# Sixteen-head attention in half steps, with projections for all heads placed by DMAs

### What is the reference?

```python
def _L1_attn_ref(x, W_Q, W_K, W_V, W_K_prime, W_O, alpha):   # HEADS = 16, HEAD_DIM = 8
    q, k, v, kp = (_heads(x @ W.T) for W in (W_Q, W_K, W_V, W_K_prime))
    attn = softmax(einsum('bhqd,bhkd->bhqk', q, k) / SCALE)
    attn_p = softmax(einsum('bhqd,bhkd->bhqk', q, kp) / SCALE)
    out = alpha * (attn @ v) + (1.0 - alpha) * (attn_p @ v)
    return out.transpose(0, 2, 1, 3).reshape(B, T, C) @ W_O.T

x = x + _layernorm(L0_attn(_layernorm(x)))
x = x + _layernorm(L0_ffn(_layernorm(x)))          # 16 experts, top 2
x = x + _layernorm(_L1_attn_ref(_layernorm(x)))    # the block that is changed
x = x + _layernorm(L1_ffn(_layernorm(x)))          # two layers of local attention
```

### Which lines change?

Steps are halved by queries: a unit of work is 256 queries and all keys, 8 products for maxima and 8 pairs of 256-column products for exponentials, so the exponentials can stand 9 bodies behind the maxima. Only the first group of heads keeps its own three projections. One projection for each of q, k and k' over all 16 heads is made in bodies 1, 3 and 5; ScalarE writes a rounded and a full copy of it, GpSimd subtracts the one from the other, and DMAs place the rows for the other three groups. The maxima go into row 31 of the one query tile, which the products for maxima leave out. Stirring falls from three products to one in each body ahead of the first exponential, and from two to none in the bodies after the last maximum. The sum of both attentions moves from VectorE to GpSimd for three groups of four.

```diff
-        waug = sb("waug", [P, 3, G, 4, 4, HD])
+        waug = sb("waug", [P, 3, 4, HD, 4])
...
-        q_max = sb("q_max", [P, 2, N], F32R)
-        q_exp = sb("q_exp", [P, 2, N], F32R)
+        qq = sb("qq", [P, 2, N], F32R)
         kk = sb("kk", [P, 2, 2, N], F32R)
+        all_hi = sb("all_hi", [P, 3, N], F32R)
+        all_lo = sb("all_lo", [P, 3, N], F32R)
         v_aug = part(0, T, HEADS, 32, arena=arena2)
-        mx = sb("mx", [P, 2, T, 4])
-        mxT = sb("mxT", [4, 2, N], F32R)
+        mx = sb("mx", [P, 2, 2, 4])
+        mxT = sb("mxT", [4, 2, N // 2], F32R)
...
-        EXP_AFTER = STEP + 5
+        HALF = STEP // 2
+        EXP_AFTER = HALF + 5
         EXPS = STEP * STEPS
-        BODIES = EXPS + EXP_AFTER + 6
-        PROJECT_IN = {}
-        for g in range(1, G):
-            PROJECT_IN |= {16 * g - 10: 3 * g, 16 * g - 3: 3 * g + 1, 16 * g + 4: 3 * g + 2}
+        COPY_OUT = EXP_AFTER + STEP + 3
+        TURN_OUT = COPY_OUT + 1
+        BODIES = TURN_OUT + EXPS - STEP + 2
+        PROJECT_IN = {1: 0, 3: 1, 5: 2}
+        QK_AT = 1
...
+            def fill_rows():
+                sp.wait_ge(s_part, 3)
+                for dst, src in ((kk[3:P:4, 1, :, :], kk[3:P:4, 0, :, :]), (qq[3:P:4, 1, :], qq[3:P:4, 0, :])):
+                    sp.dma_start(dst.bitcast(F32), src.bitcast(F32)).then_inc(s_fill, 16)
+                sp.wait_ge(s_fill, 32)
+            def place_maxima(u):
+                s, h = divmod(u, 2)
                 g, a = divmod(s, 2)
-                sp.wait_ge(s_mT, s + 1)
-                sp.wait_ge(s_qexp[a], 16 * (g + 1))
-                sp.dma_start(q_exp[24 + a:P:32, a, :].bitcast(F32), mxT[:, a, :].bitcast(F32)).then_inc(s_shift[a], 16)
-            def copy_queries(s):
-                g, a = divmod(s, 2)
-                sp.wait_ge(s_part, 3 * g + 2)
-                if g >= 1:
-                    sp.wait_ge(s_exp, 2 * STEP * (s - 1))
-                sp.dma_start(q_exp[:, a, :].bitcast(F32), q_max[:, g % 2, :].bitcast(F32)).then_inc(s_qexp[a], 16)
+                sp.wait_ge(s_mT, u + 1)
+                if u >= 2:
+                    sp.wait_ge(s_exp, STEP * (u - 1))
+                sp.dma_start(query_half(g, h)[31:P:32].bitcast(F32), mxT[:, u % 2, :].bitcast(F32))\
+                    .then_inc(s_shift[u % 2], 16)
+            def place_rows(g, kind, dst, placed):
+                hi, lo = (src[32 * g:32 * g + 32, kind, :].bitcast(F32) for src in (all_hi, all_lo))
+                for r, src in enumerate((hi, lo, hi) if kind else (hi, hi, lo)):
+                    sp.dma_start(dst[r:P:4].bitcast(F32), src).then_inc(placed, 16)
+            def place_qk(g):
+                sp.wait_ge(s_low, 2)
+                if g >= 2:
+                    sp.wait_ge(s_exp, 4 * STEP * (g - 1))
+                place_rows(g, 0, qq[:, g % 2, :], s_qk_in[g % 2])
+                place_rows(g, 1, kk[:, g % 2, 0, :], s_qk_in[g % 2])
+            def place_kp(g):
+                sp.wait_ge(s_low, 3)
+                place_rows(g, 2, kk[:, g % 2, 1, :], s_kp_in[g % 2])
...
-            for g in range(G):
-                copy_queries(2 * g)
-                place_shifts(2 * g)
-                copy_queries(2 * g + 1)
-                place_shifts(2 * g + 1)
+            fill_rows()
+            for u in range(2 * STEPS):
+                place_maxima(u)
+                if u % 4 == QK_AT and u // 4 + 1 < G:
+                    place_qk(u // 4 + 1)
+                if u % 4 == QK_AT + 1 and u // 4 + 1 < G:
+                    place_kp(u // 4 + 1)
...
+            for kind in range(3):
+                pool.wait_ge(s_split, kind + 1)
+                pool.tensor_tensor(all_lo[:, kind, :], all_lo[:, kind, :].bitcast(F32), all_hi[:, kind, :].bitcast(F32),
+                                   ALU.subtract).then_inc(s_low, 1)
...
+            for g in range(G - 1):
+                pool.wait_ge(s_onrm, 2 * g + 2)
+                first, second = (o_nrm[:, i, :, :].rearrange("p (t j) d -> p t (j d)", t=T) for i in range(2))
+                pool.tensor_tensor(att[:, :, 32 * g:32 * g + 32], first, second, ALU.add).then_inc(s_both, 1)
...
-                               bias=(0.0, k_one, kp_one)[KINDS[i % 3]]).then_inc(s_rnd, 1)
-            def shifts(s):
-                act.wait_ge(s_mps, s + 1)
-                if s >= 2:
-                    act.wait_ge(s_shift[s % 2], 16 * (s // 2))
-                act.copy(mxT[:, s % 2, :], ps[0:4, 7, :]).then_inc(s_mT, 1)
-            def exps(e):
-                w, jp = divmod(e, 2)
-                if jp == 0 and w >= 3:
+                act.activation(rnd[:, i % 2, :], ps[:, i, :], ACT.Identity,
+                               bias=k_one if KINDS[i] else 0.0).then_inc(s_rnd, 1)
+            def split(kind):
+                act.wait_ge(s_proj, 3 + kind + 1)
+                act.copy(all_hi[:, kind, :], ps[:, 7, :])
+                act.copy(all_lo[:, kind, :].bitcast(F32), ps[:, 7, :]).then_inc(s_split, 1)
+            def shifts(u):
+                act.wait_ge(s_mps, u + 1)
+                if u >= 2:
+                    act.wait_ge(s_shift[u % 2], 16 * (u // 2))
+                act.copy(mxT[:, u % 2, :], ps[0:4, 7, 0:H2]).then_inc(s_mT, 1)
+            def copy_out(s):
+                act.wait_ge(s_pv, STEP * (s + 1))
+                if s >= 1:
+                    act.wait_ge(s_ops, s)
+                act.copy(oT[:, :], ps[:, 6, :]).then_inc(s_oT, 1)
+            def one_exp(m):
+                w, j = divmod(m, 4)
+                if j == 0 and w >= 3:
                     act.wait_ge(s_pv, 2 * (w - 2))
-                for i in range(2):
-                    m = 2 * e + i
-                    act.wait_ge(s_sps, m + 1)
-                    act.activation(prob[:, w % 3, 2 * jp + i, :], ps[:, exp_bank(m), :], ACT.Exp,
-                                   scale=HD ** -0.5).then_inc(s_exp, 1)
+                act.wait_ge(s_sps, m + 1)
+                act.activation(prob[:, w % 3, j, :], ps[:, exp_bank(m), :], ACT.Exp,
+                               scale=HD ** -0.5).then_inc(s_exp, 1)
             for i in range(2):
                 rounded(i)
...
                 .then_inc(s_vaug, 1)
             rounded(2)
             for k in range(BODIES):
-                e, s, r = k - EXP_AFTER, k // STEP - 1, k % STEP
+                e = k - EXP_AFTER
+                s, r = divmod(k - COPY_OUT, STEP)
                 if 0 <= e < EXPS:
-                    exps(e)
+                    one_exp(2 * e)
+                if k % HALF == 0 and 0 < k <= EXPS:
+                    shifts(k // HALF - 1)
                 if r == 0 and 0 <= s < STEPS:
-                    shifts(s)
+                    copy_out(s)
+                if 0 <= e < EXPS:
+                    one_exp(2 * e + 1)
                 if k in PROJECT_IN:
-                    rounded(PROJECT_IN[k])
-                if r == 7 and s >= 1:
-                    act.wait_ge(s_pv, 8 * s)
-                    if s >= 2:
-                        act.wait_ge(s_ops, s - 1)
-                    act.copy(oT[:, :], ps[:, 6, :]).then_inc(s_oT, 1)
+                    split(PROJECT_IN[k])
...
-                if kind == 0 and g >= 2:
-                    for a in range(2):
-                        dve.wait_ge(s_qexp[a], 16 * (g - 1))
-                if kind and g >= 2:
-                    dve.wait_ge(s_exp, 2 * STEP * (2 * (g - 2) + kind))
-                dst = q_max[:, g % 2, :] if kind == 0 else kk[:, g % 2, kind - 1, :]
-                dve.scalar_tensor_tensor(dst, rnd[:, i % 2, :], (q_low, k_low, kp_low)[kind],
-                                         ps[:, proj_bank(i), :], ALU.mult, ALU.add).then_inc(s_part, 1)
+                dst = kk[:, 0, kind - 1, :] if kind else qq[:, 0, :]
+                dve.scalar_tensor_tensor(dst, rnd[:, i % 2, :], k_low if kind else q_low,
+                                         ps[:, i, :], ALU.mult, ALU.add).then_inc(s_part, 1)
             def maxima(n):
-                s, qt, j = n // 16, n // 4 % 4, n % 4
-                if s >= 2 and n % 16 == 0:
-                    dve.wait_ge(s_mps, s - 1)
+                u, t, j = n // STEP, n // 4 % 2, n % 4
+                if u >= 2 and n % STEP == 0:
+                    dve.wait_ge(s_mps, u - 1)
                 dve.wait_ge(s_aps, n + 1)
-                dve.tensor_reduce(mx[:, s % 2, qt, j:j + 1], ps[:, 3 + n % 3, :], AX.X, ALU.max,
+                dve.tensor_reduce(mx[:, u % 2, t, j:j + 1], ps[:, 3 + n % 3, :], AX.X, ALU.max,
...
+                if g >= 1 and a == 0:
+                    dve.wait_ge(s_both, g)
                 dve.scalar_tensor_tensor(o_nrm[:, a, :, :], o[:, :, 0:HD], alpha_sb[:, a:a + 1],
                                          rec[:, :].unsqueeze(2).to_broadcast([P, T * 4, HD]), ALU.mult, ALU.mult)\
                     .then_inc(s_onrm, 1)
-                dve.drain()
-                if a == 1:
+                if s == STEPS - 1:
...
+            def project_all(kind):
```

(202 more changed lines are left out.)

### What did one profiled run look like?

How to read it: one execution, slowest core, us unless ns; L and a number is a source line. 1 busy time by engine, 2 the same in 40 slices (tenths; PEclk the granted TensorE clock), 3 DMA queues, 4 the chain that set the end, 5 groups by cost and what they waited for, 6 DMA issues and landing times.

```text
span 376.9 us, 5957 instructions; the slowest of 8 cores (368.2 to 376.9 us)
## 1 busy us (share of the span) xinstructions
PE 321.2 (85%) x2081; PEld 174.9 (46%) x2081; DVE 239.3 (63%) x668; ACT 202.3 (54%) x451; POOL 105.2 (28%) x118
## 2 busy tenths in 40 slices
PE   0797989988989999999999985889988978998853
PEld 0484445533333333333333332557866545777642
DVE  2922752486697888988940167988453888855433
ACT  1543042111056777787877403788783568888410
POOL 1622248080000000000000232776430366644100
PEclk9999999997696999999999999999999999999976
DMA  7993000000000000000000000000000000000000
GB/s 170 348 306 121 0 1 3 1 0 30 0 29 1 30 30 29 3 30 29 3 30 0 2 1 0 0 3 1 2 2 0 1 3 0 2 0 3 1 14 14
DMA packets 5741, 11.68 MB, mean 31 GB/s; under 512 B 1408, under 2 KB 2816, under 8 KB 5584
## 3 DMA queue, kind: packets, MB, share of 16 engines
q1 hardware_dynamic: 5280, 10.75, 8.8%
q10 hardware_dynamic: 432, 0.57, 0.6%
HBM read 8.89 MB, written 0.26 MB: 24 GB/s over the span
## 4 chain that ended last, share of the span: by engine, by line
PE 50%; DVE 23%; issue 11%; ACT 4%; DVEq 4%; POOL 4%; POOLq 2%; DMA 1%; ACTq 0%
DVE mx L1004 7%; PE ps L1364 6%; PE ps L1398 6%; PE ps L1229 5%; PE ps L1352 3%; PE ps L1522 3%; PE ps L1535 3%; PE ps L1501 3%; PE ps L1312 3%; PE ps L1472 3%; PE ps L1575 2%; PE ps L1325 2%; PE ps L1549 2%; POOLq L472 2%; PE ps L1386 1%
## 5 line engine op out<-in xcount | busy, mean ns | idle before, releaser
L1004 DVE TENSOR_REDUCE mx<-ps 128x1 f32<-128x512 f32 x128 | 80.0, 684 | 15.1 <-PE ps L1364 14.8
L664 ACT ACTIVATE arena<-ps 128x512 f32<-128x512 f32 x128 | 68.8, 600 | 17.7 <-PE ps L1386 17.5
L1364 PE MATMUL ps<-kk,q_max 32*128 32x512 f32 x128 | 44.8, 533 | 4.3 <-DVE mx L1004 2.5
L1229 PE MATMUL ps<-mats 128*128 128x512 bf16 x163 | 44.9, 402 | 0.7 <-DVE ln_ve L828 0.7
L1398 PE MATMUL ps<-arena 128*32 128x256 f32 x512 | 41.6, 402 | 1.8 <-ACT oT L686 1.8
L1386 PE MATMUL ps<-q_exp,kk 32*128 32x512 f32 x128 | 43.0, 511 | 0.0
L535 POOL TENSOR_TENSOR arena<-small 128x2048 f32<-128x2048 f32 x1 | 3.6, 3597 | 129.6 <-PE ps L1398 129.6
L1364 PEld LDWEIGHTS ps<-kk,q_max 32*128 32x128 f32 x128 | 18.4, 194 | 38.2 <-DVE mx L1004 22.4
L766 ACT ACTIVATE l_p<-ps,l_nb,l_sc 128x192 f32<-128x192 f32 (+1 forms) x64 | 31.7, 507 | 5.4 <-DVE l_nb L1138 5.3
L560 POOL TENSOR_TENSOR l_p<-l_p,l_rec 128x384 f32<-128x384 f32 (+1 forms) x32 | 25.1, 786 | 33.3 <-DVE l_rec L1144 33.2
L543 POOL TENSOR_TENSOR rn<-ssq,small 128x8 f32<-128x8 f32 x16 | 26.1, 1640 | 20.9 <-DVE ssq L1094 20.9
(11 more groups left out here) (230 smaller groups left out, 554.1 us busy)
## 6 DMA issues: line engine op xcount, KB each, us to landing
q_exp<-q_max SPq DMA_DIRECT2D x8, 256.0 KB, 2.3
arena<-x SPq DMA_DIRECT2D x4, 448.0 KB, 10.4
wqkv_sb<-wqkv SPq DMA_DIRECT2D x1, 1536.0 KB, 12.7
fw_sb<-fw SPq DMA_DIRECT2D x1, 682.0 KB, 14.1
wa_sb<-ew_a SPq DMA_DIRECT2D x1, 640.0 KB, 7.1
wd_sb<-ew_d SPq DMA_DIRECT2D x1, 640.0 KB, 9.6
arena<-c_rot SPq DMA_DIRECT2D x1, 512.0 KB, 8.8
wo_sb<-wo SPq DMA_DIRECT2D x1, 512.0 KB, 14.0
```

Source lines behind the costliest of these rows:

```text
L664: act.activation(prob[:, w % 3, 2 * jp + i, :], ps[:, exp_bank(m), :], ACT.Exp, scale=HD ** -0.5).then_inc(s_exp, 1)
L1004: dve.tensor_reduce(mx[:, s % 2, qt, j:j + 1], ps[:, 3 + n % 3, :], AX.X, ALU.max, negate=True).then_inc(s_amax, 1)
L1229: pe.matmul(ps[:, bank, :], mats_bf[:, 0, 0:P], mats_bf[:, 0:2, :], start=True, stop=True)
L1364: pe.matmul(ps[:, 3 + n % 3, :], q_max[r, g % 2, qt * P:(qt + 1) * P], kk[r, g % 2, a, :], start=True, stop=True).then_inc(s_aps, 1)
```

### How fast was the old version?

| | |
|---|---|
| time, median of 3 runs | 388.81 us (388.46 to 389.36) |
| span of the profiled execution, slowest core | 376.9 us |
| spans of the 8 cores in it | 368.2 to 376.9 us |
| TensorE busy / VectorE busy / ScalarE busy | 321.2 us (85%) / 239.3 us (63%) / 202.3 us (54%) |
| products for maxima (L1364), first to last start | 85.6 to 190.0 us |
| maxima on VectorE (L1004) | 128 of 684 ns, 80.0 us |
| exponentials on ScalarE (L664) | 128 of 600 ns, 68.8 us |
| products that weigh v (L1398) | 512, 41.6 us |

### Did it help?

The edit saved 0.72% of the run time.

Measured in pairs on one chip, the changed kernel takes 387.69 us (median of 20 runs, 382.91 to 402.39) and the kernel before 389.19 us; the ratio is 0.9928, with a 95% interval of 0.9901 to 0.9955. That is 0.7% faster where 5% was forecast, and outside the range of 361 to 380 us.

What follows compares the result with a forecast made beforehand. Between 85.6 and 214.2 us three engines were taken to run at almost one pace, about 1.2 us a body. Gains of 10 (tail), 9 (head) and 1 us (shared bodies) took 20 off 388.8: 369 us, range 361 to 380.

Steps and rivals of the forecast that it cites:

- The tail: Bodies after the last maximum: four fewer and no stirring, 1.2 us each instead of 1.53; 24 to 14 us, 10 gained.
- The head: Bodies before the first exponential: thirteen taking 23 us become nine with one stirring product, 12 to 14 us; 9 us gained.
- The shared bodies: Bodies with maxima and exponentials: 51 taking 81 us become 55 at 1.22 plus 13, 80 us; 1 us gained.
- The way to the other side: Less stirring leaves shared bodies at half clock, about 2 us each: 43 us worse, about 412 us; slower outcome's chance 0.05.

Runs made afterwards that it cites:

- the first comparison: The changed kernel, unaltered, against the kernel before, in pairs on one chip: 387.69 us beside 389.19 us, ratio 0.9928.
- the later comparison: Changed kernel, kernel before and changed kernel with the output copy moved first, on one chip: 379.71 us (1.0031), 378.64 us and 367.80 us (0.9734).

### Why was the prediction wrong?

**The main cause.** The new order puts ScalarE's copy of a step's finished output behind an exponential and behind the copy of the maxima, in the body in which TensorE needs the output's bank again. TensorE waits 1.0 us for it in seven of eight steps, 7.4 us on every core, where the kernel before waited 1.8 us, and everything behind TensorE waits with it. With that copy alone moved to the start of its body the kernel took 367.80 us (0.9734 of the kernel before), where the changed kernel took 379.71 (1.0031) and the kernel before 378.64, all on one chip. So one misplaced copy took 0.0297 of 378.64, or 11.2 us (some 3 us either way by the intervals), about all that the change gained elsewhere. About 7.4 us of it are the waits as such. The middle of the attention, from the first product that weighs v to the last for maxima, is 83.5 - 74.9 = 8.6 us longer for them. Over that middle the mean granted clock is 0.87 to 0.93 by core with the late copy, with new dips inside it on all eight cores; with the early one it is 0.93 or 0.94, and the only low stretch is the one in which the middle begins. In the comparison that gave the result the copy was not moved, but the changed kernel's profile there has the same waits, 7.4 us on every core, and a middle that grew from 74.1 to 85.5 us.

**The tail** was foreseen rightly: the part behind the last maximum was to fall from 24 to 14 us by four bodies fewer and no stirring. It fell from 23.8 to 15.5 us, and to 14.2 with the copy first. The smaller stirring alone, in the kernel before, brought 5.1 us of this.

**The head**, the bodies ahead of the first exponential, was mis-sized. The prediction gave nine bodies with one stirring product 12 to 14 us "even at half clock", after 23 us for thirteen, a gain of 9 us. It counted the three all-head projections nowhere. Each takes 2.08 us at half clock, and the nine bodies took 14.4 us on a core whose clock stayed at full and up to 19.8 us on the cores at half. To the first product that weighs v the head fell from 26.3 to 21.8 us: 4.5 us gained. With the copy first it was 25.4 us on the same chip, a gain of 0.9 us, as six of the eight cores had a low clock there (0.55 to 0.63 on average, over 25 us each) and only three in the changed kernel; the moved copy comes only behind the head. The head of the kernel before was also read wrongly as "mostly at half clock": over its 23.3 us on that core the mean was 0.78, with 0.50 for some 9 us. So even with the copy first the gain is (1 - 0.9734) of 378.64, 10 us, where 20 were forecast, and the head is most of what is missing.

**The shared bodies**, in which both kinds of score run, are the step that failed: "55 bodies at 1.22 make 67, and sixteen turns of maxima, eight of output and copies add some 13: 80 us, 1 us gained". The sum spread the copies as ScalarE's work over the stretch and never asked which of TensorE's products waits for each, and behind what it queues. The middle grew from 73.5 to 83.5 us; part of the growth is four bodies more. With the copy first it is 74.9 us, 1.4 us over before with four bodies more, which is close to the 1.45 us a body of the forecast (about 52 bodies at 1.44). The sum of bodies was right and one wait was missing from it.

**The way to the other side** had been named as a clock that stays at half through the shared bodies, 412 us. It did not come: the mean clock of the middle is 0.73 to 0.95 in the comparison that gave the result and 0.87 to 0.93 in the later one of all three kernels on one chip. But the clock did matter in the first comparison, by a level that the profile before gave no hint of. There the changed kernel had no more than 0.81 on six of eight cores for 160 us, beginning in untouched code, and its attention (124.6 us long) began at 88.8 us, 5 us later than in the later comparison (83.5). In the later profiles 0.81 stood for only a few us near 20 to 27 us, in the kernel before (on four cores) and in the changed one (on two), and the changed kernel is level with before, 1.0031 (0.9987 to 1.0075). So the 0.81 isn't brought by the change alone. What sets how long it lasts, the chip or the occasion, is open, and whether the kernel before carried it in its timed runs of the first comparison is only likely: it took 389.19 us there and 378.64 in the later one, and its profiled span of 376.9 us fits the second number. If so, the gain of 0.7% measured there is that of two kernels at a lower clock, where fewer stirring and projection products are worth more; that was not shown. The Trainium skill, "TensorE: Matmul & The Clock Gate", section "Seeing it yourself", describes a peak-current limiter at 13/16 of the clock (0.8125) that takes a whole die and holds while the load lasts. The level agrees with the 0.81 here, and so does the later profile of the kernel before in that all four cores of one die had it. "Whole die" does not fit the changed kernel, since in the first comparison cores 4 and 5 read 1.00 while 6 and 7 read 0.81, and neither does the end at 180 us, while the products ran on.

### What carries over to other kernels?

In a software pipeline, count for every buffer that is used again the engine order ahead of its release: who must finish, behind what that instruction queues, and in which body the next writer stands. A copy of 0.57 us that is cheap in the sum of its engine cost 1.1 us in every step, because it stood behind a second copy that waits for TensorE's turn of the maxima. When bodies are re-timed, read the new timeline for the longest wait of the busiest engine before anything else; here it was one row. And when products move into a stretch, add them to its sum: three projections of 2.08 us were missing from the head's.

### What did the runs show of the hardware that was not expected?

- A granted clock of 0.81, neither 1.00 nor 0.50, as the highest level for about 160 us on six of eight cores at once (20 to 180 us), while the two others reached 1.00. In a later comparison the same kernel had it for about 4 us on two cores and the kernel before for about 5 us on four. The kernel before took 389.19 us in the first and 378.64 us in the later one.
- A lower mean clock beside a faster kernel: with the smaller stirring alone the cores had 0.921 to 0.948 and the kernel took 376.10 us; the kernel before took 381.23 us on that chip and had 0.954 to 0.984 in its two other profiles.
- Products whose result nobody reads kept the clock up: the changed kernel with three of them a body had a mean clock of 0.87 to 1.00 in the head and took 21.3 us there; with one, and the copy first, it had 0.55 to 0.89 on the same chip and took 23.1. The kernel before, on different chips, lost 2 us there with one (28.3 us at 0.57 to 0.65) against three (26.3 us at 0.81 to 1.00).
- One gap of about 1 us on TensorE was followed by a fall of the clock in some steps and not in others: on the changed kernel's slowest core the four weighing products behind the gap took 0.74 us and the next four 1.08 us at a clock of 0.50. The wait of 1.0 us came in seven steps, and the time that went with it was 11.2 us.
